# Order on TensorE within a half group: all message sums first, edge products in one burst, then dst products and row selections

## What was changed

In each half group TensorE now does all four message-sum tiles (jj = 0 to 3) before it transposes the selectors; before, it did two there and the other two between the edge tiles. The four edge products (f32, L894) are issued one after the other, then the four dst products (bf16, L899); before, each edge product was followed by its dst product. The four row-selection tiles (L871) all follow the last dst product; before, the first of them stood ahead of the last edge tile. The instructions, their operands and the waits stay the same; only their order on TensorE changes.

```diff
--- before.py
+++ after.py
@@ -885,20 +885,21 @@
                         pe.matmul(bank[H_BANK + h][:, t * D:(t + 1) * D], eT[h][:, t * P:(t + 1) * P], wc[:, 2, :],
                                   start=(t == 0), stop=False, skip_group_check=True)
 
-                def edge_tile(g, k, h, t):
-                    if t == 0 and not below(g, 0, 1):
+                def edges_times_w(g, k, h):
+                    if not below(g, 0, 1):
                         pe.wait_ge(eT_ready, 2 * g + h + 1)
                         pe.wait_ge(st_ready, 2 * g + h - 1)
-                    o = bank[H_BANK + h][:, t * D:(t + 1) * D]
-                    if not below(g, 0, 1):
-                        pe.matmul(o, eT[h][:, t * P:(t + 1) * P], wc[:, 2, :], start=(t == 0), stop=False, skip_group_check=True)
-                    if h == 0 and t == 0:
+                        for t in range(4):
+                            pe.matmul(bank[H_BANK + h][:, t * D:(t + 1) * D], eT[h][:, t * P:(t + 1) * P], wc[:, 2, :], start=(t == 0), stop=False,
+                                      skip_group_check=True)
+                    if h == 0:
                         pe.wait_ge(hdt_made, g + 1)
                         pe.wait_ge(w_ready[k], g // RING * 32 + 32)
-                    pick_t = hot_dT[k % 2][0:WR, (4 * h + t) * P:(4 * h + t + 1) * P]
-                    mm = pe.matmul(o, pick_t, win[0:WR, k, h, :], start=False, stop=(t == 3), skip_group_check=True)
-                    if t == 3:
-                        mm.then_inc(h_done, 1)
+                    for t in range(4):
+                        pick_t = hot_dT[k % 2][0:WR, (4 * h + t) * P:(4 * h + t + 1) * P]
+                        mm = pe.matmul(bank[H_BANK + h][:, t * D:(t + 1) * D], pick_t, win[0:WR, k, h, :], start=False, stop=(t == 3),
+                                       skip_group_check=True)
+                    mm.then_inc(h_done, 1)
 
                 ranks(0, 0)
 
@@ -917,25 +918,14 @@
                             first_edges(0)
                             first_edges(1)
                         if summing:
-                            sum_tile(s, c, 0)
-                            sum_tile(s, c, 1)
+                            sum_pair(s, c)
                         if selecting:
                             turn_selectors(s, c)
                         if h == 0 and not (isinstance(g, int) and g == NG - 1):
                             ranks(g + 1, slot(k, 1))
-                        edge_tile(g, k, h, 0)
-                        if summing:
-                            sum_tile(s, c, 2)
-                        edge_tile(g, k, h, 1)
-                        if summing:
-                            sum_tile(s, c, 3)
-                        edge_tile(g, k, h, 2)
+                        edges_times_w(g, k, h)
                         if selecting:
-                            select_tile(s, c, at, 0)
-                        edge_tile(g, k, h, 3)
-                        if selecting:
-                            for jj in range(1, SJ):
-                                select_tile(s, c, at, jj)
+                            select_a(s, c, at)
                         t = 2 * g + h
                         if t in COUNTED:
                             count_groups(*COUNTED[t])
```

## The program it belongs to

```python
# x (6250, 128), src, dst (100000,), edge_attr (100000, 128); src[i] is the row that edge i adds to
msg_in = concatenate([x[src], x[dst], edge_attr], axis=-1)     # (100000, 384)
h = msg_in @ W + b                                             # W (384, 128)
h = layernorm(h) * gamma + beta
out = segment_sum(relu(h), src, num_segments=6250)
return layernorm(x + out)
```

## The kernel as it stood

| | before |
|---|---|
| time, median of 3 runs | 1291.91 us (1291.34 to 1305.07) |
| profiled execution, its own time | 1306.25 us |
| its span | 1304.4 us |
| PE busy | 1006.0 us (77%) |
| DVE busy | 978.2 us (75%) |
| ACT busy | 712.0 us (55%) |
| POOL busy | 823.9 us (63%) |
| granted TensorE clock, mean | 0.907 |
| 300 to 500 us: PE, DVE, ACT, POOL busy | 164.04, 150.69, 118.49, 153.97 us of 200 |
| 1080 to 1250 us (drain): PE, DVE, ACT, POOL busy | 112.62, 136.31, 99.36, 27.48 us of 170 |

### Profiler output for the unedited kernel

How to read it: one execution, slowest core, us unless ns; L and a number is a source line. 1 busy time by engine, 2 the same in 40 slices (tenths; PEclk the granted TensorE clock), 3 DMA queues, 4 the chain that set the end, 5 groups by cost and what they waited for, 6 DMA issues and landing times.

```text
span 1304.4 us, 37359 instructions
## 1 busy us (share of the span) xinstructions
PE 1006.0 (77%) x10448; PEld 918.1 (70%) x10449; DVE 978.2 (75%) x2882; ACT 712.0 (55%) x2787; POOL 823.9 (63%) x810
## 2 busy tenths in 40 slices
PE   6788988988788878787788788888888884577720
PEld 5667878877687877787777777778777884466620
DVE  7695456887777777787678777777777784599988
ACT  3323236665565555565556556555655664377652
POOL 0268757777777777777777777777777777100050
PEclk9898788999989889999889889998989998799975
DMA  7676447776676667666666667677676753333302
GB/s 211 191 214 178 150 148 206 203 185 182 177 196 183 168 181 179 182 194 177 179 181 185 179 177 183 181 182 181 184 187 169 198 137 88 88 89 94 85 11 88
DMA packets 183119, 213.71 MB, mean 164 GB/s; under 512 B 51350, under 2 KB 132458, under 8 KB 182928
## 3 DMA queue, kind: packets, MB, share of 16 engines
q1 hardware_dynamic: 156892, 158.81, 47.9%
q0 software_dynamic: 25088, 51.83, 11.0%
q10 hardware_dynamic: 948, 0.79, 0.2%
HBM read 144.85 MB, written 66.47 MB: 162 GB/s over the span
## 4 chain that ended last, share of the span: by engine, by line
DVE 22%; PE 18%; DMA 17%; issue 14%; ACT 12%; POOL 12%; DVEq 4%; SPq 0%; POOLq 0%; ACTq 0%
DMA rows<-p,pos_idx 14%; POOL rows L650 12%; ACT late L1088 8%; DVE late L1458 6%; PE bank L847 4%; PE bank L894 4%; DVE room L1442 4%; DVEq L461 2%; DVE room L1434 2%; DVE late L1467 2%; ACT p L1061 2%; DMA tabB<-room 2%; DVE rstd L1450 1%; PE bank L742 1%; PE bank L861 1%
## 5 line engine op out<-in xcount | busy, mean ns | idle before, releaser
L650 POOL DMA_INDIRECT rows<-p,pos_idx x784 | 804.3, 1026 | 307.8 <-issue 271.7
L847 PE MATMUL bank<-late 128*128 128x129 f32 x1728 | 336.8, 308 | 151.6 <-DVE room L1434 145.2
L847 PEld LDWEIGHTS bank<-late 128*128 128x128 f32 x1728 | 254.2, 204 | 190.9 <-issue 184.5
L894 PE MATMUL bank<-wc,turn 128*128 128x128 f32 x1552 | 346.4, 313 | 12.1 <-ACT turn L1057 11.9
L1088 ACT ACTIVATE late<-room 128x128 f32<-128x128 f32 x864 | 256.1, 298 | 42.4 <-DVE room L1442 40.8
L894 PEld LDWEIGHTS bank<-wc,turn 128*128 128x128 f32 x1552 | 258.0, 209 | 20.9 <-ACT turn L1057 18.4
L1080 ACT COPY room<-bank 128x512 bf16<-128x512 bf16 x216 | 126.8, 587 | 263.7 <-PE bank L861 246.7
L1458 DVE SCALAR_TENSOR_TENSOR late<-room,rstd,floor 128x128 f32<-128x128 f32 x864 | 245.8, 347 | 0.6 <-issue 0.5
L871 PE MATMUL bank<-room 128*128 x2592 | 225.3, 223 | 0.1
L1057 ACT COPY turn<-bank 128x512 f32<-128x512 f32 x196 | 114.6, 585 | 165.7 <-PE bank L797 165.4
L1434 DVE TENSOR_TENSOR room<-room,bank 128x129 f32 x432 | 124.8, 289 | 76.8 <-issue 65.4
(11 more groups left out here) (200 smaller groups left out, 1095.0 us busy)
## 6 DMA issues: line engine op xcount, KB each, us to landing
p<-in_edge_attr_dram SPq DMA_DIRECT2D x98, 512.0 KB
room<-rows SPq DMA_DIRECT2D x260, 129.0 KB
near_bc<-near SPq DMA_DIRECT2D x98, 256.0 KB
late<-rows SPq DMA_DIRECT2D x172, 129.0 KB
rows<-p,pos_idx POOLq DMA_INDIRECT x784
rows<-fill SPq DMA_DIRECT2D x49, 129.0 KB, 4.1
win<-tabB SPq DMA_DIRECT2D x196, 31.5 KB
tabB<-room SPq DMA_DIRECT2D x12, 384.0 KB, 3.6
```

Source lines behind the costliest of these rows:

```text
L650: nc.gpsimd.indirect_dma_start(rows_ap, bass.IndirectOffsetOnAxis(pos_idx[:, k, j:j + 1], 0), stage[:, k, j, :], None).then_inc(st_free[k] ...
L847: mm = pe.matmul(o[:, jj // UJ, :], sel[kk][:, jj, :], msg_room[:, kk % 2, jj, :], start=(jj % UJ == 0), stop=(jj % UJ == UJ - 1))
L894: pe.matmul(o, eT[h][:, t * P:(t + 1) * P], wc[:, 2, :], start=(t == 0), stop=False, skip_group_check=True)
```

## Measured

The edit cost 1.3% of the run time.

| | before | after |
|---|---|---|
| time, median of 10 runs | 1302.28 us (1289.6 to 1311.17) | 1314.07 us (1313.0 to 1323.42) |
| ratio | | 1.0131, 95% interval 1.0089 to 1.0172 |
| profiled execution, its own time | 1306.25 us | 1308.46 us |
| PE, DVE, ACT, POOL busy | 1006.0, 978.2, 712.0, 823.9 us | 983.4, 971.7, 708.7, 837.0 us |
| all 784 scatters, busy | 804.3 us, 1026 ns each | 817.4 us, 1043 ns each |

What follows compares the result with a forecast made beforehand. The prediction took GpSimd's scatters and their landing as the limit, not TensorE. Later selector transposes cost 14 us, less two thirds given back, so about 4 us more: 1296 us, between 1279 and 1311 us.

Steps and rivals of the forecast that it cites:

- GpSimd's scatters run almost back to back: From about 180 to 1080 us: GpSimd's scatters, with their landing, set the pace; 617 gaps are the ordinary 0.30 us.
- the 58 gaps: GpSimd's gaps that end with ScalarE's staging copy, 180 to 1080 us: 22.6 us, only about 5 us above ordinary gaps.
- the selector transposes come 0.5 us later: On TensorE, transposes follow four sum tiles instead of two, so come about 0.5 us later, once per group for h = 0.
- 14 us at most: Cost of the later transposes through staging copy and first scatter: about 0.17 us per group over 85 groups.
- The string transposes, squares, staging copy, scatter: In the half with h = 0, ScalarE's squares and copy, then the first scatter, follow the transposes gaplessly, 709.18 to 711.83 us.
- VectorE's selectors no longer wait for the sums: On VectorE: the sums end over 1 us earlier, so the selectors' wait of 55.8 us for them vanishes.
- a longer wait for the landing: VectorE waits 66.0 us for scatters to land before computing positions; most of the vanished 55.8 us would move there.
- the landing is no real limit: Alternative case: the vanished 55.8 us of selector waits shorten VectorE's rounds, ending faster at about 1277 us; no separate chance given.
- 4 us more: Net forecast for the whole kernel: 14 us of later transposes less two thirds given back, giving 1296 us.

## Review

### Why the prediction was wrong

The measured outcome is 1.3% slower. The main cause: VectorE's row selectors (the one-hot form of the row numbers of a unit pair) no longer paused behind its block one-hot (that of the edges' blocks), because the message sums for which they had waited were done earlier; scatters of GpSimd that start at the head of this run of VectorE instructions can then be held up to its end. GpSimd's scatters are the pace of the kernel, and the 640 scatters of groups 16 to 95 took 662.9 us instead of 651.9 us, which is all of the 11.1 us by which that stretch grew. Thirteen of them, held through the row selectors as well, took about 0.6 us longer than those that start in the same place and are let in before (2.30 against 1.70 us, 2.04 against 1.44 us): an estimate of 8 us of the 11. The rest is spread over others, as those that start during the one-hot (1104 ns before, 1235 ns after, on average). With nothing but a wait of about 0.1 us put back on VectorE, behind the one-hot, the changed kernel ran at 0.9998 of the time of before (0.9966 to 1.0031), no scatter took over 1.8 us, and the scatters summed to 657.4 us.

Point by point:

- That GpSimd's scatters run almost back to back and set the pace: right, and more so than was said. In no kernel of this study was a gap between scatters longer than 0.32 us in groups 16 to 95. Of the 58 gaps, 22.6 us in all, that the view puts down to ScalarE's copy, one was 5.2 us long and lay before group 16; the others were ordinary gaps of 0.3 us in which ScalarE happened to finish. The staging of a group ended 13.0 us (median; at least 6.7 us) before the first scatter of the group in the kernel before, and 13.0 us (at least 10.2 us) after, by the starts and ends in the traces: the scatter did not hang on the copy that happened to end beside it.
- That the selector transposes come 0.5 us later and push the staging copy and the first scatter, 14 us at most: wrong. The transposes were later, but GpSimd's gaps stayed at 195 us, so nothing of this reached it; with only the sums moved, and so the transposes as late, they did too. The string transposes, squares, staging copy, scatter was read from four rows that touched each other in time; touching was taken for depending.
- That VectorE's selectors no longer wait for the sums, and most of that turns into a longer wait for the landing: the first half is right (55.8 us gone), the second in part (the landing wait rose by 29.8 us, the wait for ScalarE's roots by 57.1 us). But the lost wait was booked as harmless or as a small gain. This is the step that failed. It took the duration of a scatter to be fixed, and so a wait on an engine with time to spare to be worth nothing. The removed wait was the pause in which GpSimd got through: with the sums alone moved, the 640 scatters took the same 11.1 us more.
- That, if the landing is no real limit, the time ends faster, at about 1277 us: wrong. VectorE's rounds did not set the pace; its wait for landings, up by 29.8 us while the scatters stayed back to back, reads as that of an engine that has run ahead by the whole staging ring.
- The forecast of 1296 us, between 1279 and 1311 us, also started from 1292 us, the median of three runs that spread over 1%. Ten runs put before at 1302 us. From there the forecast of 4 us more would have been 1306 us, still below the 1314 us measured; the sum is wrong by its missing term and not only by its start.

Shown: the early sums alone give the loss (1.0166 with nothing else changed); the missing pause is what makes the scatters over 1.8 us, and the shortest pause takes the loss of time back; VectorE's instructions lengthen scatters (its one-hot made twice: 1.0407, with 42.5 us more in the 640 scatters).

Not settled, first: how much the place of VectorE's work against the scatters costs by itself. With two sum tiles late again, but the burst of edge products kept, the kernel was at 1.0060 (1.0028 to 1.0093) with 664.4 us of scatters, and with a pause of 0.6 us instead of 0.1 us at 1.0070 (1.0035 to 1.0105) with 661.8 us, both with no scatter over 1.8 us; and with the pause of 0.1 us the scatters stayed 5.5 us above the 651.9 us of before. Second, the beginning: the first 16 groups took 191.8 us before and 197.0 us with only the sums moved, but 180.9 to 184.0 us in the changed kernel and all its variants. That would speak for a gain by the new order of edge and dst products; but before with the one-hot made twice, which has the old order, took 21.2 us for groups 8 and 9, as quick as the change (21.9 us), against 31.5 us before. With one profiled execution of each this stays open.

### What to carry to other kernels

When GpSimd sets the pace, look at the spread of the durations of its instructions, not only at its gaps, and lay a long one beside VectorE's timeline: the work of an engine that is "not the bottleneck" can be what the bottleneck waits for inside its own instruction. A wait on such an engine is not free to take away, and a tiny one, even on its own last instruction, can pay: 0.1 us per group went with the 1.3% here. Before a wait in a profile is read as a dependency, check that it is longer than the ordinary gap of that engine.

### What the runs showed of the hardware

The duration of a scatter depends on what VectorE runs when it starts. These are means over the 640 scatters of before and of after, each put to the last VectorE instruction that had started: 1464 and 1829 ns when it starts during the dst selectors (bf16, one SBUF tensor against a scalar; 32 and 23 scatters), 1104 and 1235 ns during the block one-hot, 1061 and 1139 ns during the row selectors, against 0.96 us for the median. When it starts during the scaled messages, four instructions of 0.35 us, it is only 1006 and 1020 ns. A held scatter ends 0.84 to 0.85 us after the end of the VectorE instruction that released it, in all five examples above.

The Trainium skill, page "SBUF — State Buffer", section "Who interferes with whom", says that VectorE and GpSimd share one pair of SBUF ports under an exclusive lock, that a VectorE instruction in a two-port mode (which `tensor_scalar` can enter) or with two SBUF inputs against a GpSimd instruction that reads SBUF takes it, and that the second to issue blocks fully. The long scatters here agree with that: those held took up to 2.3 us, against 0.96 us undisturbed.

The same section infers that `tensor_tensor` does not hold up the generation of descriptors, since it takes only the read side. The measurement differs for these indirect scatters, and decides: in the kernel with the one-hot moved away from the dst selectors, scatters that start in the first 0.1 us of that `tensor_tensor`, which has both inputs in SBUF, take 1393 ns on average (3 scatters), and those that start 0.2 to 0.3 us into it 1172 ns (12 scatters). Whether it is the reading of the positions from SBUF or the generation of descriptors that is held, no run here separates.

That a run of such instructions without a gap can hold a scatter up through all of them, and that a gap of some 0.04 us between two of them lets it in, is shown by the kernels with the short pause (1.71 us) and without it (2.30 us for a scatter that starts in the same place). It does so for some starts only: in the changed kernel, for 13 of 18 that began during the dst selectors and none of 33 that began during a one-hot with the row selectors right behind it.
